# Code search on one core: low halves of the tokens summed by TensorE in two pieces, copied by ScalarE, tokens turned in two halves

### What is the reference?

```python
x = x + _L0_conv_ref(_gn(x), L0_conv_weights1, L0_conv_weights2)     # x: (8, 64, 256, 256)
# layer 1 on flat = _gn(x).reshape(-1, 64), embeddings (64, 1024)
distances = y_sq + e_sq - 2.0 * (flat @ embeddings)
codes = jnp.argmin(distances, axis=1)
quantized = jnp.take(embeddings.T, codes, axis=0)
x = x + quantized.reshape(x.shape)
```

### What was edited?

VectorE's subtraction goes. In its place TensorE makes the low half in two pieces of 8 tiles, each a float32 matmul of Y by the identity and a float16 matmul of the high half by the negative identity, added in a bank of PSUM. It does so behind the scores of tiles 3 and 11, and each piece takes one turn in the banks 4 and 5 of the odd scores; the tiles behind it move on by one bank. ScalarE copies the bank to YS as float16 behind its Relu of the same tile. The transpose and the copy into t2 are made in halves of 8 tiles, with a semaphore for each half; the scores of tile 0 wait for the first, those of tile 8 for the second, and the next high half waits for both transposes. Some small steps of TensorE and ScalarE move by one tile (the second part of the inverse transform, the normalised float32 copy, the transform's evictions, one pair of sums).

```diff
--- before.py
+++ after.py
@@ -57,6 +57,8 @@
 NT = CG * H * W // D // P
 ROW = 3 * D + 4
 TA = 8
+LOW = (3, 11)
+HT = (slice(0, NT // 2), slice(NT // 2, NT))
 DC = float((2 * (H - 1)) * (2 * (W - 1)))
 EPS = 1e-5
 E_SCALE = 2.0 ** 14
@@ -97,6 +99,16 @@
 
     def group(self, half):
         return Group(self.i, 2 * self.r + half)
+
+
+def place(k):
+
+    return k + sum(k > at for at in LOW)
+
+
+def low_place(h):
+
+    return LOW[h] + 1 + h
 
 
 def need(eng, sem, count):
@@ -139,6 +151,7 @@
         avg = sb("avg", [P, P])
         ones = sb("ones", [D, P])
         mhalf = sb("mhalf", [P, B])
+        nid = sb("nid", [P, P], F16)
         avg_all = sb("avg_all", [P, P])
         consts = ((fh, c_fh), (fw, c_fw), (ih, c_ih), (iw, c_iw), (ident, c_id), (gmask, c_gm), (rmask, c_rm))
 
@@ -241,8 +254,9 @@
             sem("b_" + n) for n in "inv t conv x1 sq st delta2 ve rs rr nb".split())
         b_y, b_yl, b_sc, b_rl, b_ttr, b_mi, b_p, b_red, b_dot, b_sel, b_pr, b_fin = (
             sem("b_" + n) for n in "y yl sc rl ttr mi p red dot sel pr fin".split())
-        turned = [sem(f"turned{n}") for n in range(2)]
-        t2_in = [sem(f"t2_in{n}") for n in range(2)]
+        b_ls = sem("b_ls")
+        turned = [[sem(f"turned{h}{n}") for n in range(2)] for h in range(2)]
+        t2_in = [[sem(f"t2_in{h}{n}") for n in range(2)] for h in range(2)]
 
         def hold(eng, name, count):
 
@@ -343,21 +357,25 @@
             for r in range(3):
                 load_modes(Group(0, r))
 
-            def turn_y(g):
-
-                need(sp, b_yl, g.n + 1)
+            def turn_y(g, h):
+
+                need(sp, b_yl, 2 * g.n + h + 1)
                 hold(sp, "sp", g.n)
-                need(sp, b_sc, NT * (g.n - 1))
+                if h == 0:
+                    need(sp, b_sc, NT * (g.n - 1))
+                    hold(sp, "sp", g.n)
+                sp.dma_start_transpose(t1[:, g.buf2, HT[h]],
+                                       YS[:, HT[h]].rearrange("p k f -> p (k f)")).then_inc(turned[h][g.buf2], 16)
+
+            def copy_yh(g, h):
+                need(sp, turned[h][g.buf2], 16 * (g.visit(2) + 1))
                 hold(sp, "sp", g.n)
-                sp.dma_start_transpose(t1[:, g.buf2], YS[:].rearrange("p k f -> p (k f)")).then_inc(turned[g.buf2], 16)
-
-            def copy_yh(g):
-                need(sp, turned[g.buf2], 16 * (g.visit(2) + 1))
-                sp.dma_start(t2[0:D, g.buf2], t1[0:D, g.buf2]).then_inc(t2_in[g.buf2], 16)
+                sp.dma_start(t2[0:D, g.buf2, HT[h]], t1[0:D, g.buf2, HT[h]]).then_inc(t2_in[h][g.buf2], 16)
 
             load_modes(Group(0, 3))
-            turn_y(Group(0, 0))
-            copy_yh(Group(0, 0))
+            for h in range(2):
+                turn_y(Group(0, 0), h)
+                copy_yh(Group(0, 0), h)
 
             def body(i):
                 for r in range(U):
@@ -366,8 +384,9 @@
                     if Group(i, r + 4).exists():
                         load_modes(Group(i, r + 4))
                     if Group(i, r + 1).exists():
-                        turn_y(Group(i, r + 1))
-                        copy_yh(Group(i, r + 1))
+                        for h in range(2):
+                            turn_y(Group(i, r + 1), h)
+                            copy_yh(Group(i, r + 1), h)
                     if Group(i, r - 1).exists():
                         store_y(Group(i, r - 1))
 
@@ -503,32 +522,53 @@
                 need(pe, b_sq, g.n + 1)
                 nc.tensor.matmul(conv[:, 0, 0:2], avg_all[:], sums[:], start=True, stop=True).then_inc(b_st, 1)
 
+            def low_sums(g, h):
+
+                need(pe, b_y, g.n + 1)
+                hold(pe, "pe", g.n)
+                need(pe, b_rl, NT * (g.n - 1) + LOW[h])
+                hold(pe, "pe", g.n)
+                low = bank[4 + low_place(h) % 2][:].rearrange("p (k d) -> p k d", d=D)
+                nc.tensor.matmul(low, ident[:], Y[:, g.buf4, HT[h]], start=True, stop=False)
+                nc.tensor.matmul(low, nid[:], YS[:, HT[h], 0:D], start=False, stop=True).then_inc(b_ls, 1)
+
             def scores(g, k):
                 n = NT * g.n + k
-                if k == 0:
-                    need(pe, t2_in[g.buf2], 16 * (g.visit(2) + 1))
+                if k % (NT // 2) == 0:
+                    need(pe, t2_in[k // (NT // 2)][g.buf2], 16 * (g.visit(2) + 1))
                     hold(pe, "pe", g.n)
                 need(pe, b_ttr, n - 3)
-                need(pe, b_rl, n - 1)
+                one = Group(g.i, g.r + 1)
+                if one.exists() and place(k) - 2 in (low_place(0), low_place(1)):
+                    hold(pe, "pe", g.n)
+                    need(pe, b_yl, 2 * one.n + int(place(k) - 2 == low_place(1)) + 1)
+                elif place(k) - place(k - 1) == 2:
+                    hold(pe, "pe", g.n)
+                    need(pe, b_rl, n)
+                else:
+                    hold(pe, "pe", g.n)
+                    need(pe, b_rl, n - 1)
                 for rows, tile, codes in ((P, t1, eh), (D + 3, t2, el)):
                     for e in range(2):
-                        last = nc.tensor.matmul(bank[4 + k % 2 if e else k % 4][:], tile[0:rows, g.buf2, k],
+                        last = nc.tensor.matmul(bank[4 + place(k) % 2 if e else k % 4][:], tile[0:rows, g.buf2, k],
                                                 codes[0:rows, e], start=rows == P, stop=rows != P)
                 last.then_inc(b_sc, 1)
 
             def body_b(i):
                 for r in range(U):
-                    g, three, four = Group(i, r), Group(i, r + 3), Group(i, r + 4)
+                    g, one, three, four = (Group(i, r + n) for n in (0, 1, 3, 4))
                     for k in range(NT):
                         scores(g, k)
+                        if one.exists() and k in LOW:
+                            low_sums(one, LOW.index(k))
                         if three.exists():
                             if k == 4:
                                 add_x(three, 0)
                             if k == 5:
                                 inverse_w(three, 0)
-                            if k == 6:
+                            if k == 7:
                                 add_x(three, 1)
-                            if k == 7:
+                            if k == 8:
                                 inverse_w(three, 1)
                             if k == 14:
                                 statistics(three)
@@ -541,6 +581,9 @@
                     add_x(Group(0, r), t)
                     inverse_w(Group(0, r), t)
                 statistics(Group(0, r))
+                if r == 0:
+                    low_sums(Group(0, 0), 0)
+                    low_sums(Group(0, 0), 1)
             inverse_h(Group(0, 3))
             body_b(0)
             with pe.Fori(1, NI - 1) as i:
@@ -647,8 +690,9 @@
 
             def high_half(g):
                 need(act, b_nb, g.n + 1)
-                need(act, turned[1 - g.buf2], 16 * Group(g.i, g.r + 1).visit(2))
-                hold(act, "act", g.n)
+                for h in range(2):
+                    need(act, turned[h][1 - g.buf2], 16 * Group(g.i, g.r + 1).visit(2))
+                    hold(act, "act", g.n)
                 xg = X[:, g.buf8].rearrange("p (k d) -> p k d", d=D)
                 nc.scalar.activation(YS[:, :, 0:D], xg, ACT.Identity, bias=nb, scale=rr)
 
@@ -666,24 +710,31 @@
                 nc.scalar.activation(prod[:, k], prod[:, k], ACT.Identity,
                                      accum_out=dot[:, k:k + 1]).then_inc(b_dot, 1)
 
+            def low_half(g, h):
+                need(act, b_ls, 2 * g.n + h + 1)
+                low = bank[4 + low_place(h) % 2][:].rearrange("p (k d) -> p k d", d=D)
+                nc.scalar.copy(YS[:, HT[h], D:2 * D], low).then_inc(b_yl, 1)
+
             def relu(g, k):
                 n = NT * g.n + k
                 need(act, b_sc, n + 1)
                 need(act, b_ttr, n - 3)
-                nc.scalar.activation(R[:, k % 4], bank[4 + k % 2][:], ACT.Relu).then_inc(b_rl, 1)
+                nc.scalar.activation(R[:, k % 4], bank[4 + place(k) % 2][:], ACT.Relu).then_inc(b_rl, 1)
 
             def body_b(i):
                 for r in range(U):
                     g, before, one, two, three = (Group(i, r + n) for n in (0, -1, 1, 2, 3))
                     for k in range(NT):
                         relu(g, k)
-                        if before.exists() and k in (10, 12, 13, 14):
+                        if one.exists() and k in LOW:
+                            low_half(one, LOW.index(k))
+                        if before.exists() and k in (9, 12, 13, 14):
                             for n in range(2):
-                                sum_product(before, NT - TA + 2 * (10, 12, 13, 14).index(k) + n)
+                                sum_product(before, NT - TA + 2 * (9, 12, 13, 14).index(k) + n)
                         if one.exists():
                             if k == 0:
```

(20 more changed lines are left out.)

### What did one profiled run look like?

The page is one execution under the profiler, slowest core; times in us unless marked ns, Lnnn a source line. Parts: engine busy times, 40 slices in busy tenths (PEclk is TensorE's granted clock), DMA queues, the critical chain, the costliest instruction groups (busy, mean ns, idle before and its releaser), DMA issues. The chain is left out here.

```text
span 8454.2 us, 130164 instructions
## 1 busy us (share of the span) xinstructions
PE 6593.2 (78%) x24080; PEld 2517.9 (30%) x24080; DVE 6832.2 (81%) x18796; ACT 4369.8 (52%) x11681; POOL 4970.5 (59%) x4614
## 2 busy tenths in 40 slices
PE   7987877777787777777777777777777777777776
PEld 3465222222222222222222222222222222222222
DVE  7742888888888888888888888888888888888887
ACT  2322555555555555555555555555555555555554
POOL 0001666666666666666666666666666666666666
PEclk9997888888888888888888888878888888888887
DMA  7986554444444444444454444444444444444444
GB/s 256 312 215 119 119 120 120 116 116 116 116 115 116 115 115 116 115 117 115 116 120 114 116 118 117 117 117 117 116 116 115 115 116 116 115 115 116 116 122 97
DMA packets 1110238, 1073.54 MB, mean 127 GB/s; under 512 B 690656, under 2 KB 830752, under 8 KB 1109472
## 3 DMA queue, kind: packets, MB, share of 16 engines
q1 hardware_dynamic: 895968, 651.56, 29.0%
q0 software_dynamic: 196608, 411.30, 21.4%
q10 hardware_dynamic: 16896, 4.20, 0.3%
HBM read 722.32 MB, written 143.01 MB: 102 GB/s over the span
## 5 line engine op out<-in xcount | busy, mean ns | idle before, releaser
L980 POOL DMA_INDIRECT arena<-table,idx x4096 | 4155.8, 1015 | 2668.3 <-DVE idx L882 1338.5
L515 PE MATMUL bank<-eh,t 128*128 128x512 f16 x8192 | 2937.4, 446 | 1700.6 <-ACT arena L673 1068.0
L673 ACT ACTIVATE arena<-bank 128x512 f32<-128x512 f32 x4096 | 2426.9, 596 | 3482.0 <-PE bank L515 1664.1
L872 DVE CUSTOM_DVE_ANT_0 arena<-bank,arena 128x512 f32<-128x512 f32 x4096 | 2778.2, 678 | 1216.3 <-ACT arena L673 910.0
L515 PE MATMUL bank<-el,t 67*128 67x512 f16 x8192 | 2897.6, 440 | 0.0
L882 DVE FIND_INDEX8 idx<-mx,arena 128x8 uint32<-128x512 f32 x4096 | 2805.4, 685 | 0.0
L515 PEld LDWEIGHTS bank<-eh,t 128*128 128x128 f16 x8192 | 681.6, 108 | 3711.6 <-issue 2040.9
L515 PEld LDWEIGHTS bank<-el,t 67*128 67x128 f16 x8192 | 914.2, 112 | 1310.2 <-issue 595.9
L987 POOL TENSOR_TENSOR X<-X,arena 128x1024 f32<-128x1024 f32 x256 | 606.4, 2369 | 14.1 <-DVE arena L909 7.8
L499 PE MATMUL conv<-iw,Ts 64*128 64x512 f32 x1024 | 580.3, 647 | 0.0
L494 PE MATMUL conv<-X,ident 128*128 128x512 f32 x1024 | 538.7, 607 | 5.8 <-ACT Ts L610 5.8
(11 more groups left out here) (102 smaller groups left out, 3627.5 us busy)
## 6 DMA issues: line engine op xcount, KB each, us to landing
X<-x SPq DMA_DIRECT2D x512, 512.0 KB, 4.2
y<-X SPq DMA_DIRECT2D x256, 512.0 KB
t<-t SPq DMA_DIRECT2D x256, 256.0 KB
arena<-table,idx POOLq DMA_INDIRECT x4096
arena<-w SPq DMA_DIRECT2D x12, 2048.0 KB, 22.8
arena<-w SPq DMA_DIRECT2D x64, 128.0 KB, 2.8
spec<-Fs SPq DMA_DIRECT2D x256, 16.0 KB, 3.5
Xc<-spec SPq DMA_DIRECT2D x16, 256.0 KB, 8.6
```

The lines of the kernel that those rows point to most:

```text
L515: last = nc.tensor.matmul(bank[4 + k % 2 if e else k % 4][:], tile[0:rows, g.buf2, k], codes[0:rows, e], start=rows == P, stop=rows != P)
L673: nc.scalar.activation(R[:, k % 4], bank[4 + k % 2][:], ACT.Relu).then_inc(b_rl, 1)
L872: V.tensor_tensor_reduce(out=Fm[:, k % 4], in0=bank[k % 4][:], in1=R[:, k % 4], scale=1.0, scalar=-3.0e38, op0=ALU.add, op1=ALU.max, accum ...
L980: G.indirect_dma_start(out=q[:, g.buf2, k], out_offset=None, in_=table, in_offset=bass.IndirectOffsetOnAxis(ap=idx[:, g.buf2, k, 0:1], axis=0)
```

### How long did it take before?

| | |
|---|---|
| time, median of 3 runs | 8466.46 us (8449.41 to 8470.5) |
| the profiled execution | 8456.06 us, its span 8454.2 us |
| TensorE busy | 6593.2 us (78%) |
| VectorE busy | 6832.2 us (81%) |
| ScalarE busy | 4369.8 us (52%) |
| GpSimd busy | 4970.5 us (59%) |
| granted TensorE clock, mean | 0.832 |
| low half on VectorE (L888) | 308.6 us, 256 times |
| Relu on ScalarE (L673) | 2426.9 us, 4096 times, 596 ns each |

### What was expected?

The prediction took the DMA path to set the 29.4 us group; after the change, TensorE's 25.3 us or less plus 1 to 2 us of waits gave 26.8 us, 670 us less over 256 groups: 7,800 us, between 7,450 and 8,350.

### Faster or slower?

The kernel now needs 1.8% more time.

The changed kernel takes 8618.04 us (median of 8 runs, 8575.98 to 8626.91) where the kernel before took 8461.7 us beside it: a ratio of 1.018, with a 95% interval of 1.0162 to 1.0198. It is slower, and the predicted 7,800 us and its range are missed on the other side. Averaged over 200 groups of each trace, a group takes 30.57 us instead of 29.95 us.

The account below looks back on a forecast made before the run.

Parts of the forecast that it names:

- the path over the DMAs: Between groups: low half, transpose, copy into t2, next first scores; said to set the period, with 5.8 us idle.
- the 8% forecast: Whole kernel: 2.6 us less in each of 256 search groups, 670 us less in all.
- VectorE would be the bound: Search phase: VectorE loses 1.2 us a group and becomes the bound with 23.6 us.
- the prediction's own sum: Search group: TensorE 25.3 us or less, with 1 to 2 us of waits left, summed to 26.8 us.
- Its period of 29.4 us: Search phase before the change: one group takes about 500 / 17 = 29.4 us, 256 groups some 7,530 us.
- the low sums cost 2.2 us of TensorE: TensorE, each group: two float32 and two float16 matmuls added, about 2.2 us at full clock.
- The way to the other side: Low sums between scores wait for ScalarE's copies, cost 4.3 us at low clock; time near 8,700 us; slower 0.11.
- TensorE's mean clock: TensorE in the search phase: fewer waits leave its clock higher; no size given.

### Why was the prediction wrong?

**The main cause.** The change gives each piece of the low half one turn in the two banks of the odd scores. The tile behind that turn then needs the bank of the tile just before it, and TensorE may start it only when ScalarE's Relu of that tile is done, where elsewhere it runs one tile ahead. With the turning in halves and the moved steps, VectorE still making the low half, the ratio to the kernel before was 0.991. With the two bank turns added to that kernel and left empty it was 1.021: 3.0% for the waits alone, about 0.9 us a group. Nothing else that was measured alone cost as much.

The traces show where. Mean idle time of VectorE ahead of its maximum, in us a group, between 1500 and 8300 us of each trace:

```
tile                           4     5     6     12    15    all 16
kernel before                0.00  0.01  0.05  1.06  1.25   4.83
halves and moved steps       0.00  0.02  0.09  0.30  0.65   3.74
the same, two empty turns    0.12  0.90  0.69  0.28  1.01   4.77
changed kernel               0.28  0.24  0.56  1.56  0.93   6.06
```

At tiles 5 and 6 VectorE began its maximum on average 1.24 and 0.61 us behind the end of the Relu without the turns, 0.37 and 0.22 us with empty turns, and 0.30 and 0.21 us in the changed kernel: ScalarE's lead is used up. In the changed kernel the waits at tiles 4 to 6 and 12 are 2.64 us a group against 0.41 us with the halves and moved steps, which is nearly all of the 2.32 us by which the 16 differ. The bank turns alone can account for tiles 4 to 6 (1.08 us a group in the changed kernel, 1.71 us with empty turns). They do not account for tile 12, where the wait is 0.28 us with empty turns and 0.30 us without: there the changed kernel also has ScalarE's wait for the second low sum, ahead of the Relu of tile 12. One such place of its trace:

```profile
4424.22 0.38 PE L533 MATMUL bank<-YS,nid 128*128 128x512 f16 x1
...
4429.40 0.59 ACT L716 CAST YS<-bank 128x512 f16<-128x512 f32 x1 [3.73 <-remote]
4429.89 1.15 ACT L667 ACTIVATE squares<-X,mean_all 128x1024 f16<-128x1024 f32 x1
4430.94 0.19 ACT L667 ACTIVATION_READ_ACCUMULATOR squares<-X,mean_all 128x1 f32 x1
4431.03 0.59 ACT L722 ACTIVATE arena<-bank 128x512 f32<-128x512 f32 x1
```

How that 1.56 us divides was not tried.

**That the path over the DMAs set the period: wrong, and this is the step that carried the gain.** The prediction took the matmul behind 5.8 us of idle time for the first scores of a group, and the copy into t2 for what it waited for. It was the third tile. The first two tiles' scores had started 7.8 us earlier, at 4424.95, so their tokens were there, and between 2000 and 7000 us of the trace no wait of TensorE is put down to that copy; the third waited for ScalarE's Relu of the first tile, which started at 4432.11. Turning in halves alone was worth 0.6% (ratio 0.9936), not the greater part of the 8% forecast.

**That VectorE would be the bound with 1.2 us a group less: wrong in size.** With 1.0 us a group taken from VectorE and given to nobody the ratio was 0.9906, 59 us of the 256 us taken. Of what the change buys this is the upper end, and it is small. In the prediction's own sum TensorE, at 25.3 us a group, stood above VectorE's 23.6 us. Its period of 29.4 us, from 17 groups counted in 500 us, was also short: it measures 29.95 us.

**That the low sums cost 2.2 us of TensorE at full clock: the duration was right, its price was over-rated.** A piece measures 1.08 us. Two more float32 matmuls a group without new waits cost 1.0%, and the changed kernel without its float32 work was not faster (ratio 1.041 on another chip than the 1.018). TensorE's mean clock did rise, from 0.832 to 0.857, and its idle time ahead of the scores fell from 1700.6 to 1143.8 us, as forecast.

**The way to the other side** was named, as low sums that wait for copies in TensorE's order, with a time near 8,700 us. The direction and nearly the size came out (8618.04 us). The size is luck as far as the runs show: its sum was TensorE's work at the low clock, where the clock rose; what it missed is the wait that is there even with no work, since a turn in a ring of two banks takes the overlap from the tile behind it.

**What stays open.** The halves (0.994), VectorE's relief (0.991) and the float32 work (1.010) were each measured alone, and the bank turns add 0.030; the product, about 1.024, lies near the 1.018 measured, though separate effects need not multiply like this. The changed kernel gave 1.026 without its added semaphore steps and 1.041 with its low sums made of zeros; these two ran on one chip, so the chip is not what parts them, and why less work gave more time was not settled. With the sums of zeros VectorE waits 0.65 us a group at tile 12 but 2.50 us at tile 15, where TensorE's results come latest in that kernel (3.1 us of late Relu starts a group). The changed kernel itself was measured on another chip. Its loop over 8 groups also no longer stays with TensorE: 288 blocks of instructions were fetched for it against 25. TensorE was idle 2.3 us ahead of the first tile of a loop pass, against 0.25 us before, or about 0.26 us a group. With the low sums made of zeros the loop was short enough (27 blocks) and the gap gone, and the kernel was no faster, so this is a part at most. The low sum's wait at tile 12 was not measured alone.

### What carries over to other kernels?

A turn in a ring of two buffers isn't free because the buffer looks idle: the user behind it falls back on the buffer of its direct predecessor, and two engines that overlapped run one after the other. Here two such turns in 16 tiles, with nothing in them, cost 3.0%. Price it by that lost overlap, at a place where the consumer has no lead, before pricing the work put in. And before a wait is put down to a DMA, count the tiles from the last step of the group: the matmul behind the gap may not be the one that the DMA feeds.

### What did the runs show of the hardware?

In most groups of the kernel before (181 of 228 between 1500 and 8300 us) ScalarE started a Relu over 3 us after the recorded end of the matmuls that it needed, with nothing else left for it to wait for that the trace shows. In one of them two tiles' scores were recorded from 4424.95 to 4427.0, and the Relu that needed the first of them started at 4432.11, though VectorE had long freed its buffer. The clock was at its full level until 4430 us and at half from 4431 to 4437 us:

```profile
4407.00:4430.00 23.00, 18.89 (x72) 6.69 (x70) 22.60 (x65) 13.41 (x40) 17.48 (x17) 1.00 0.59 145
4431.00:4437.00 6.00, 4.24 (x10) 1.41 (x11) 3.75 (x12) 4.68 (x7) 4.92 (x5) 0.50 0.37 111
4438.00:4457.00 19.00, 15.78 (x60) 5.42 (x58) 17.68 (x48) 10.69 (x34) 11.78 (x12) 1.00 0.53 129
```

(Columns: stretch, its length, busy TensorE, its weight loads, VectorE, ScalarE, GpSimd, granted clock, DMA share, GB/s, of the kernel before.) So the low clock came in the stall, behind TensorE's last recorded matmul, and did not start it. What holds the results back is open. The granted clock took the levels 1.00 and 0.50 in these stretches, 2.4 and 1.2 GHz. The Trainium skill's page "TensorE: Matmul & The Clock Gate", Part 1, lists 1.2 GHz for an idle and 2.4 GHz for a busy array as the two states of the clock gate; the stretches agree. All such late starts of ScalarE's Relus summed to 6.5 us a group before and to 5.0 us after, where its new copies have 0.6 us more. Not all of it is time of the kernel, as VectorE's waits ahead of its maximum are 4.83 and 6.06 us in all.

The instruction queue q8 moved 25 blocks (0.41 MB) before and 288 (4.72 MB, 16.4 KB each) after: 263 more, or some 9 for each of the 30 passes of the search loop. The Trainium skill's page "Runtime: NRT & Kernel Launch", section "Instruction fetch mechanics", gives TensorE an instruction memory of 128 KiB, or 2048 instructions, refilled in blocks of 16 KiB; the size of the blocks agrees. That a loop just past what is kept is fetched anew on each pass is how the counts of this case read; no run varied the length of the loop alone.
